# The second depthwise convolution without GpSimd: five jobs on VectorE, one on TensorE

## The chip, the core and the metric

The kernel runs on one core of one Trainium2 chip. A core has TensorE (matmuls), VectorE, ScalarE, GpSimd, and a queue engine (SyncE) that issues DMAs. Each engine works through its own list of instructions in order; semaphores tie the lists together. The metric is the device time of one execution in microseconds (us), smaller is better. All times in this document are measured on the chip.

## The reference

The input is two images of 96 channels of 48 x 48 points. The network has a first layer (a state-space scan between convolutions) and a second layer (a spectral mixer and a quantized feed-forward net). The change lies in the last third of the first layer, where `u` has 192 channels:

```python
t = jax.nn.relu(bn(conv2d(u, c1_w, c1_b), bn1_g, bn1_b, bn1_m, bn1_v))                  # 192 -> 384, 1x1
t = jax.nn.relu(bn(conv2d(t, c2_w, c2_b, groups=2 * E, pad=1), bn2_g, bn2_b, bn2_m, bn2_v))  # 3x3, depthwise
t = conv2d(t, c3_w, c3_b)                                                               # 384 -> 96, 1x1
s = t.mean((2, 3))
s = jax.nn.relu(s @ se1_w.T + se1_b)
s = jax.nn.sigmoid(s @ se2_w.T + se2_b)
return t + t * s[:, :, None, None]
```

The second line is the one at issue: each of 384 channels of two images is convolved with its own 3 x 3 filter, nine taps for each point, in 32-bit floats. Its result goes through bias, batch norm and relu, and then into a 1x1 convolution.

## The kernel before

The program is a row of blocks, each with one list of instructions for every engine and a barrier at its end: `front`, `scan` (most of the time), `gate`, `conv_mlp`, `spectral_in`, `spectral`, `ffn`. The change touches `conv_mlp` alone (lines 958 to 1202).

**Jobs.** 384 channels are three tiles of 128, and there are two images, so the convolution has six jobs, each 128 partitions by 2304 points; jobs 0 to 2 belong to image 0, jobs 3 to 5 to image 1. A job's input lies in `xpad`, with a border of zeros, so that each tap is a shifted window of the same tile (`window`, line 996). The results go to `acc`: `c_acc` for image 0, and for image 1 `s.ysum`, which up to then is the input of the up projection.

**Up projection.** TensorE (`up`, line 1021) works job by job in `up_order`, six pieces of 384 columns for each, two 32-bit matmuls for a piece, into four PSUM banks in turn. ScalarE (`up_relu`, line 1081) evacuates each piece with batch norm and relu into `xpad`. TensorE may only be four pieces ahead of it.

**The convolution, three ways.** VectorE has jobs 0, 1 and 3 whole: the first tap is a multiplication (line 1186), the other eight multiply a window by the tap's weight and add the running sum (line 1189, one instruction for each tap, each behind the one before). GpSimd has job 2 and the first 32 of 48 image rows of job 4: ScalarE makes each product (`products`, line 1091, two buffers `c_prod`), GpSimd adds it to the sum (line 1016). VectorE takes the other 16 rows of job 4. TensorE has job 5 (`convolve`, line 1033): nine matmuls with diagonal matrices for each piece, once all jobs have been up-projected; ScalarE evacuates them (`convolved_relu`, line 1114).

**What follows.** ScalarE applies batch norm and relu to each finished job in place (`relu`, line 1101), job 4 in six pieces. TensorE (`down`, line 1045) sums the three tiles of an image into three PSUM banks in turn, six pieces for an image; ScalarE (`down_bias`, line 1121) evacuates them and adds up each piece. VectorE sums the pieces (line 1194), TensorE and ScalarE do the small gate with its sigmoid (lines 1068, 1157, 1070, 1160), and VectorE scales the image and adds the input (line 1200).

**Order.** The order on each engine is written out by hand; on ScalarE (lines 1128 to 1160) products, relus and evacuations are interleaved, and a wait of one holds all behind it. VectorE starts a job when the evacuations of its `xpad` are counted (line 1180), image 1 only when all six jobs are up-projected, as its results overwrite the up projection's input.

Of the kernel before, what the change touches and what calls it, by code (L numbers as in the profile page):

```python
# [22 lines left out]
ALU = mybir.AluOpType  # L23
ACT = mybir.ActivationFunctionType
AX = mybir.AxisListType

B, C, H, W = 2, 96, 48, 48
L = H * W
T = B * L
E, N, R, K = 192, 16, 6, 4  # L30
EM = 128
# [4 lines left out]
NPIECE = L // PIECE  # L36
# [48 lines left out]
def rows(ap):  # L85
    return ap.rearrange("p (h w) -> p h w", w=W)
# [850 lines left out]
CV_B1, CV_BN1, CV_W, CV_B2, CV_BN2, CV = 0, 1, 5, 14, 15, 19  # L937
# [20 lines left out]
def conv_mlp(nc, d, s):  # L958
# [4 lines left out]
    with ExitStack() as ctx:  # L963
        sb = lambda name, shape, dt=F32: ctx.enter_context(nc.sbuf_tensor(name, shape, dt))
        sem = s.sem
        n_m = 2 * E // EM
# [3 lines left out]
        xpad = sb("c_xpad", [EM, B * n_m, PADW * PADW])  # L970
        acc0 = sb("c_acc", [EM, n_m, L])
        acc = lambda job: acc0[:, job, :] if job < n_m else s.ysum[:, job - n_m, :]
        prod = sb("c_prod", [EM, 2, L])
        diag = sb("c_diag", [EM, 9, EM])
        x = sb("c_x", [C, B, L])
        part = sb("c_part", [C, B, NPIECE])
# [2 lines left out]
        scale = sb("c_scale", [C, B])  # L979
        ps = ctx.enter_context(nc.psum_tensor("c_ps", [128, 8, BANK], F32))  # L980
        diag_done = sem("c_diag_done")
        prod_done, prod_added, pe_conv_done = sem("c_prod_done"), Count(sem("c_prod_added")), sem("c_pe_conv_done")
        x_in = sem("c_x_in")
        pads_zero, aff_step = sem("c_pads_zero"), Count(sem("c_aff_step"))
        aff_std, up_done, up_evac = sem("c_aff_std"), sem("c_up_done"), sem("c_up_evac")
# [3 lines left out]
            sem("c_pool_done"), sem("c_se_mm"), sem("c_se_act"), sem("c_scale_done"), sem("c_x1_done"))  # L989
        block = ctx.enter_context(nc.Block())  # L990
        jobs = [(b, m) for b in range(B) for m in range(n_m)]
        pool_jobs, pe_job = (2, 4), 5
        dve_jobs = [0, 1, 3]
        up_order = [2, 0, 1, 3, 4, 5]
        pool_rows = (H, H - 16)
        window = lambda job, q, y0=0, n=H: padded(xpad[:, job, :])[:, y0 + q // 3:y0 + q // 3 + n, q % 3:q % 3 + W]

        @block.sync
# [4 lines left out]
        @block.gpsimd  # L1003
        def _(pool):
            pad = xpad[:, :, :].rearrange("p j (h w) -> p j h w", w=PADW)
            for edge in (pad[:, :, 0, :], pad[:, :, PADW - 1, :], pad[:, :, 1:PADW - 1, 0], pad[:, :, 1:PADW - 1, PADW - 1]):
                nc.gpsimd.memset(edge, 0.0).then_inc(pads_zero, 1)

            for r, job in enumerate(pool_jobs):
                cols = slice(0, W * pool_rows[r])  # L1010
                for q in range(1, 9):
                    pool.wait_ge(prod_done, 9 * r + q + 1)
                    if q > 1:
                        pool.wait_ge(prod_added.sem, prod_added.n)
                    a = prod[:, 0, cols] if q == 1 else acc(job)[:, cols]
                    prod_added.inc(nc.gpsimd.tensor_tensor(acc(job)[:, cols], a, prod[:, q % 2, cols], ALU.add))
            pool.wait_ge(prod_added.sem, 16)

        @block.tensor
        def _(pe):  # L1020
# [51 lines left out]
        @block.scalar  # L1072
        def _(act):

            act.wait_ge(vec_in, 16)
            for q, col in enumerate((CV_BN1 + 3, CV_BN2 + 3)):
                nc.scalar.activation(aff[:, :, q, 0], cvec[:, :, col], ACT.Sqrt, bias=s.eps[:, 0:1]).then_inc(aff_std, 1)
            act.wait_ge(aff_step.sem, 4)
            act.wait_ge(pads_zero, 4)

            def up_relu(r):
                job = up_order[r]
                m = job % n_m
                for j in range(NPIECE):
                    i = r * NPIECE + j
                    act.wait_ge(up_done, i + 1)
                    nc.scalar.activation(padded(xpad[:, job, :])[:, 1 + 8 * j:9 + 8 * j, 1:1 + W],
                                         rows(ps[:, i % 4, 0:PIECE]), ACT.Relu, scale=aff[:, m, 0, 0:1],
                                         bias=aff[:, m, 0, 1:2]).then_inc(up_evac, 1)

            def products(r, q):

                job, n = pool_jobs[r], pool_rows[r]
                act.wait_ge(up_evac, NPIECE if r == 0 else NPIECE * len(jobs))
                if r or q >= 2:
                    act.wait_ge(prod_added.sem, 8 * r + (0 if q < 2 else max(q - 2, 1)))
                m = job % n_m
                nc.scalar.activation(rows(prod[:, q % 2, 0:W * n]), window(job, q, 0, n), ACT.Copy,
                                     scale=cvec[:, m, CV_W + q:CV_W + q + 1]).then_inc(prod_done, 1)

            def relu(job, j=None):

                b, m = jobs[job]
                if job in pool_jobs:
                    act.wait_ge(prod_added.sem, 8 * (pool_jobs.index(job) + 1))
                    if job == pool_jobs[1]:
                        act.wait_ge(conv_done, len(dve_jobs) + 1)
                else:
                    act.wait_ge(conv_done, dve_jobs.index(job) + 1)
                a = acc(job) if j is None else acc(job)[:, j * PIECE:(j + 1) * PIECE]  # L1110
                nc.scalar.activation(a, a, ACT.Relu, scale=aff[:, m, 1, 0:1],
                                     bias=aff[:, m, 1, 1:2]).then_inc(conv_relu[b], 1)

            def convolved_relu(j):
                b, m = jobs[pe_job]
                act.wait_ge(pe_conv_done, j + 1)
                i = len(jobs) * NPIECE + j
                nc.scalar.activation(acc(pe_job)[:, j * PIECE:(j + 1) * PIECE], ps[:, i % 4, 0:PIECE],
                                     ACT.Relu, scale=aff[:, m, 1, 0:1], bias=aff[:, m, 1, 1:2]).then_inc(up_evac, 1)

            def down_bias(b):
                for j in range(NPIECE):
                    i = b * NPIECE + j
                    act.wait_ge(down_done, i + 1)
                    nc.scalar.activation(s.x1[:, b, j * PIECE:(j + 1) * PIECE], ps[0:C, 4 + i % 3, 0:PIECE], ACT.Identity,
                                         bias=se_b[:, 0:1], accum_out=part[:, b, j:j + 1]).then_inc(down_evac, 1)

            act.wait_ge(se_in, 48)
            for r in range(len(jobs)):
                up_relu(r)  # L1130
                for q in range(2 * r, min(2 * r + 2, 9)):
                    products(0, q)
            relu(0)
            convolved_relu(0)
            relu(2)
            products(1, 0)
            products(1, 1)
            convolved_relu(1)
            products(1, 2)
            relu(1)  # L1140
            products(1, 3)
            convolved_relu(2)
            products(1, 4)
            convolved_relu(3)
            products(1, 5)
            products(1, 6)
            convolved_relu(4)
            products(1, 7)
            convolved_relu(5)
            products(1, 8)  # L1150
            relu(3)
            down_bias(0)
            for j in range(NPIECE):
                relu(4, j)
            down_bias(1)
            act.wait_ge(se_mm, 1)
            nc.scalar.activation(hidden[:, :], ps[0:E // 4, 7, 0:B], ACT.Relu, scale=1.0 / L,
                                 bias=se_b[0:E // 4, 1:2]).then_inc(se_act, 1)
            act.wait_ge(se_mm, 2)
            nc.scalar.activation(scale[:, :], ps[0:C, 7, 8:8 + B], ACT.Sigmoid, bias=se_b[:, 2:3]).then_inc(se_act, 1)  # L1160

        @block.vector
        def _(dve):
# [11 lines left out]
            for q in range(9):  # L1175
                nc.vector.tensor_scalar(diag[:, q, :], ident[:, :], cvec[:, pe_job % n_m, CV_W + q:CV_W + q + 1], None,
                                        ALU.mult).then_inc(diag_done, 1)
            for r, job in enumerate(dve_jobs + [pool_jobs[1]]):
                b, m = jobs[job]
                dve.wait_ge(up_evac, NPIECE * (r + 2) if b == 0 else NPIECE * len(jobs))  # L1180
                y0 = pool_rows[1] if job in pool_jobs else 0
                out = rows(acc(job))[:, y0:H]
                for q in range(9):
                    w = cvec[:, m, CV_W + q:CV_W + q + 1]
                    if q == 0:
                        tap.inc(nc.vector.tensor_scalar(out, window(job, q, y0, H - y0), w, None, ALU.mult))
                    else:
                        dve.wait_ge(tap.sem, tap.n)
                        tap.inc(nc.vector.scalar_tensor_tensor(out, window(job, q, y0, H - y0), w, out,  # L1189
                                                               ALU.mult, ALU.add))  # L1190
                dve.wait_ge(tap.sem, tap.n)
                dve.sem_inc(conv_done, 1)
            dve.wait_ge(down_evac, B * NPIECE)
            nc.vector.tensor_reduce(pooled[:, :], part[:, :, :], AX.X, ALU.add).then_inc(pool_done, 1)
            dve.wait_ge(se_act, 2)
# [509 lines left out]
class State:  # L1705
# [5 lines left out]
    def sem(self, name):  # L1711
        return self.ctx.enter_context(self.nc.semaphore(name))
# [158 lines left out]
```

## Time and profile before

| | us |
|---|---|
| median of 3 runs | 2522.25 (2516.12 to 2527.44) |
| profiled execution | 2522.44 |
| span of its trace | 2520.5 |
| busy: TensorE, VectorE, ScalarE, GpSimd | 2131.5, 2076.5, 1814.7, 1571.3 |
| `conv_mlp`, in the trace | 1965.4 to 2141.4 |
| its last VectorE tap ends | 2118.0 |

Times in the rows are counted from the start of the span. An engine that is busy does not for that reason set the end: what counts is which wait ends last in a stretch. Small differences between engines' clocks and modelled ends of matmuls are part of the trace. An instruction's duration in a group is the mean of the group where the row says so. PEclk is the clock that TensorE was granted, 1.00 being its full 2.4 GHz.

### The profile page before, as it was taken

To read this page: it belongs to the slowest core of one execution; us is meant where nothing else is said; L and a number is where in the kernel's file an instruction comes from. 1 tells how busy PE (TensorE), PEld (TensorE's weight loads), DVE (VectorE), ACT (ScalarE), POOL (GpSimd) and SP (SyncE) were. 2 spreads that over 40 slices of the span, in tenths; PEclk is the share of its full clock that TensorE was granted. 3 is DMA by queue.
4 is the path that set the end of the run, shared out by engine and by line. 5 is a ranking of instruction groups with operands and counts; after the bars stand their busy time and mean duration, and the time that the engine had idled before them with its cause. 6 is when DMAs were issued, how large, how long until landed. Compare 5 with 4: busy or idle time off the path is not lost. (4 is left out here: it accounts for less than half of the span.)

```text
span 2520.5 us, 31667 instructions
## 1 busy us (share of the span) xinstructions
PE 2131.5 (85%) x8970; PEld 1308.2 (52%) x8970; DVE 2076.5 (82%) x5328; ACT 1814.7 (72%) x2425; POOL 1571.3 (62%) x1387
## 2 busy tenths in 40 slices
PE   6588888888888898889888888988878783699995
PEld 3245555545555554555555455555545441499972
DVE  7389999999999999999999999999983696733336
ACT  2298888888888888988888888888954543333336
POOL 3567887778788777878877887787772553000001
PEclk9689999999999999999999999999999996799996
DMA  2331122212112221211222121121101100103010
GB/s 66 128 67 41 35 54 48 46 35 58 41 37 54 48 44 35 58 41 37 54 47 45 35 58 41 38 54 37 29 12 52 28 1 0 37 1 78 1 49 29
DMA packets 229025, 107.04 MB, mean 42 GB/s; under 512 B 193379, under 2 KB 224923, under 8 KB 227416
## 3 DMA queue, kind: packets, MB, share of 16 engines
q1 hardware_dynamic: 228576, 104.36, 17.6%
q8 instruction: 78, 1.28, 0.2%
q14 instruction: 91, 0.75, 0.1%
q0 software_dynamic: 112, 0.53, 0.1%
q10 hardware_dynamic: 168, 0.12, 0.0%
HBM read 74.74 MB, written 30.21 MB: 42 GB/s over the span
## 5 line engine op out<-in xcount | busy, mean ns | idle before, releaser
L481 PE MATMUL n_ps_s<-s_u,s_tri 123*123 123x384 f32 (+1 forms) x2432 | 1071.1, 529 | 154.2 <-DVE s_u L773 151.7
L773 DVE SCALAR_TENSOR_TENSOR s_u<-s_phi,n_bc,n_ps_s 123x192 f32<-123x192 f32 x2432 | 886.3, 405 | 82.5 <-PE n_ps_s L481 82.5
L763 DVE SCALAR_TENSOR_TENSOR s_u<-s_u,n_bc,n_ps_x 122x192 f32<-122x192 f32 x2432 | 887.1, 405 | 8.7 <-ACT s_u L569 4.8
L671 POOL TENSOR_TENSOR n_half<-s_u 122x384 f32<-122x384 f32 x608 | 613.2, 1020 | 301.5 <-DVE s_u L773 296.1
L552 ACT ACTIVATE s_phi<-n_ps_z 123x512 f32<-123x512 f32 x912 | 530.2, 596 | 140.7 <-PE n_ps_z L451 136.4
L481 PEld LDWEIGHTS n_ps_s<-s_u,s_tri 123*123 123x123 f32 (+1 forms) x2432 | 377.6, 193 | 393.2 <-issue 201.6
L564 ACT ACTIVATE s_u<-s_phi,s_eps 122x1024 f32<-122x1024 f32 x456 | 522.3, 1145 | 0.0
L569 ACT ACTIVATE s_u<-s_u 122x1024 f32<-122x1024 f32 x456 | 465.6, 1058 | 0.0
L451 PEld LDWEIGHTS n_ps_z<-n_ad,n_z 96*123 96x123 bf16 x1824 | 244.9, 144 | 340.7 <-issue 168.5
L451 PE MATMUL n_ps_z<-n_ad,n_z 96*123 96x256 bf16 x1824 | 363.8, 292 | 33.5 <-ACT s_phi L552 13.0
L675 POOL TENSOR_TENSOR n_half<-n_half 122x384 f32<-122x384 f32 x304 | 320.0, 1053 | 11.9
L1662 POOL TENSOR_TENSOR s_x<-s_x,q_y 96x512 f32<-96x512 f32 x9 | 10.5, 1169 | 360.8 <-ACT q_y L1655 360.8
L509 PEld LDWEIGHTS n_ps_y<-s_ident,n_quad 122*128 122x128 f32 x1216 | 149.4, 194 | 27.5 <-POOL n_quad L683 7.3
L683 POOL TENSOR_TENSOR n_quad<-n_half 122x384 f32<-122x384 f32 x152 | 152.1, 1001 | 11.9
L509 PE MATMUL n_ps_y<-s_ident,n_quad 122*128 122x122 f32 x1216 | 149.6, 277 | 6.7 <-POOL n_quad L683 6.7
L1506 ACT ACTIVATE p_v<-p_ps 96x384 f32<-96x384 f32 x48 | 41.9, 873 | 126.2 <-PE p_ps L1427 82.4
L1521 DVE COPY p_v<-p_ps 96x384 f32<-96x384 f32 x48 | 41.3, 860 | 89.3 <-PE p_ps L1427 45.2
L467 PE MATMUL n_ps_z<-n_dbc,s_wdt 12*128 12x488 f32 (+1 forms) x120 | 70.3, 699 | 27.5 <-ACT n_dt L541 25.9
L644 POOL TENSOR_TENSOR s_low<-n_dt,n_xg 128x1464 f32<-128x1464 f32 (+1 forms) x19 | 58.9, 3100 | 37.0 <-ACT n_dt L541 36.7
L1189 DVE SCALAR_TENSOR_TENSOR c_acc<-c_xpad,s_cvec,c_acc 128x2304 f32<-128x2304 f32 x16 | 80.7, 5045 | 0.6
L784 DVE TENSOR_TENSOR_SCAN n_dt<-n_dt,n_cum_last 128x488 f32<-128x488 f32 (+1 forms) x48 | 60.3, 1260 | 18.4 <-POOL s_low L644 18.4
L1427 PE MATMUL p_ps<-s_f,s_hri 96*96 96x192 f32 x384 | 65.6, 336 | 10.8 <-PEq L1263 10.8
(210 smaller groups left out, 2393.6 us busy)
## 6 DMA issues: line engine op xcount, KB each, us to landing
n_z<-zc_scratch SPq DMA_DIRECT2D x912, 45.8 KB, 2.6
zc_scratch<-n_parts SPq DMA_DIRECT2D x48, 366.0 KB, 3.0
n_xg<-xi_scratch SPq DMA_DIRECT2D x15, 732.0 KB, 4.5
s_tw<-in_tw SPq DMA_DIRECT2D x8, 648.0 KB, 4.7
xi_scratch<-s_phi SPq DMA_DIRECT2D x3, 1152.0 KB, 4.2
xi_scratch<-s_u SPq DMA_DIRECT2D x3, 1152.0 KB, 8.2
p_ti<-in_ti SPq DMA_DIRECT2D x8, 432.0 KB, 3.7
zc_scratch<-n_parts SPq DMA_DIRECT2D x12, 274.5 KB, 2.7
```

Source lines behind the costliest of these rows:

```text
L451: mm = nc.tensor.matmul(ps_z[0:ROWS + 1, i % 2, h * N * DE:(h + 1) * N * DE], zt[:, a % ZR, pos, :], ad[:, a // KSTEPS % 2, gd, :], start= ...
L481: nc.tensor.matmul(ps_s[0:ROWS + 1, i % 3, 0:2 * E], s.tri[0:n, :], xs[0:n, j % B, p * 2 * E:(p + 1) * 2 * E], start=True, stop=True).then ...
L509: mm = nc.tensor.matmul(ps_y[:, t * ROWS:(t + 1) * ROWS], src, unit, start=(a == 0), stop=(a == len(srcs) - 1))
L552: nc.scalar.activation(phi[0:ROWS + 1, j % PR, q * BANK:(q + 1) * BANK], ps_z[0:ROWS + 1, at["z", j, q] % 2, :], ACT.Exp, scale=-1.0).then ...
L564: nc.scalar.activation(gs[0:ROWS, j % 2, wide(h)], phi[0:ROWS, j % PR, wide(h)], ACT.Ln, bias=s.eps[0:ROWS, 1:2]).then_inc(log_done, 1)
L569: nc.scalar.activation(gs[0:ROWS, j % 2, wide(h)], gs[0:ROWS, j % 2, wide(h)], ACT.Exp, scale=-1.0).then_inc(g_done, 1)
L671: p_.tensor_tensor(half[:, i, :], x[:, 0:2 * E], x[:, 2 * E:4 * E], ALU.add).then_inc(halved, 1)
L675: half_step.inc(p_.tensor_tensor(half[:, i, :], half[:, i, :], half[:, i + 1, :], ALU.add))
L683: p_.tensor_tensor(quad[:, j % B, :, lo:lo + E], two(0), two(2), ALU.add).then_inc(quad_done, 1)
L763: ins = v_.scalar_tensor_tensor(by_gd(xs[0:ROWS, j % B, n * E:(n + 1) * E]), by_state(gs[0:ROWS, j % 2, :], n), scalar(j, ROWS, 0, n), by_ ...
L773: ins = v_.scalar_tensor_tensor(by_gd(xs[0:ROWS + 1, j % B, n * E:(n + 1) * E]), by_state(phi[0:ROWS + 1, j % PR, :], n), scalar(j, ROWS + ...
L1189: tap.inc(nc.vector.scalar_tensor_tensor(out, window(job, q, y0, H - y0), w, out, ALU.mult, ALU.add))
```

## The change

GpSimd keeps only the zeroing of `xpad`'s border. VectorE has jobs 0 to 4, eight taps each; the first tap of each is a ScalarE Copy with the weight as its scale (`start_taps`), which VectorE waits for. Job 4 is convolved in three strips of 16 rows, each with all its eight taps and a signal of its own, so that ScalarE's relu can follow in pieces. TensorE keeps job 5, which is up-projected fourth. ScalarE's order is written anew, with the sigmoid's table loaded ahead of the last relus.

```diff
-        prod = sb("c_prod", [EM, 2, L])
...
-        pool_jobs, pe_job = (2, 4), 5
-        dve_jobs = [0, 1, 3]
-        up_order = [2, 0, 1, 3, 4, 5]
-        pool_rows = (H, H - 16)
+        pe_job, last_job, CUT = 5, 4, 3
+        dve_jobs = [0, 1, 2, 3, 4]
+        up_order = [0, 1, 2, 5, 3, 4]
...
-            for r, job in enumerate(pool_jobs):
-                cols = slice(0, W * pool_rows[r])
-                for q in range(1, 9):
-                    pool.wait_ge(prod_done, 9 * r + q + 1)
-                    if q > 1:
-                        pool.wait_ge(prod_added.sem, prod_added.n)
-                    a = prod[:, 0, cols] if q == 1 else acc(job)[:, cols]
-                    prod_added.inc(nc.gpsimd.tensor_tensor(acc(job)[:, cols], a, prod[:, q % 2, cols], ALU.add))
-            pool.wait_ge(prod_added.sem, 16)
+            pool.wait_ge(pads_zero, 4)
...
-            def products(r, q):
...
+            def start_taps(job):
+
                 m = job % n_m
-                nc.scalar.activation(rows(prod[:, q % 2, 0:W * n]), window(job, q, 0, n), ACT.Copy,
-                                     scale=cvec[:, m, CV_W + q:CV_W + q + 1]).then_inc(prod_done, 1)
+                act.wait_ge(up_evac, NPIECE * (len(jobs) if job >= n_m else up_order.index(job) + 1))
+                nc.scalar.activation(rows(acc(job)), window(job, 0), ACT.Copy,
+                                     scale=cvec[:, m, CV_W:CV_W + 1]).then_inc(first_tap, 1)
...
+                act.wait_ge(conv_done, job + 1 if j is None else last_job + 1 + j * CUT // NPIECE)
...
             act.wait_ge(se_in, 48)
-            for r in range(len(jobs)):
+            for r in range(3):
                 up_relu(r)
-                for q in range(2 * r, min(2 * r + 2, 9)):
-                    products(0, q)
+                start_taps(up_order[r])
+            up_relu(3)
+            up_relu(4)
             relu(0)
+            up_relu(5)
+            relu(1)
+            start_taps(3)
+            start_taps(4)
             convolved_relu(0)
+            convolved_relu(1)
             relu(2)
-            products(1, 0)
...
+            for j in range(2, NPIECE):
+                convolved_relu(j)
             relu(3)
             down_bias(0)
+            act.preload_act_table_set("sigmoid_and_others")
             for j in range(NPIECE):
-                relu(4, j)
+                relu(last_job, j)
             down_bias(1)
...
+            for r, job in enumerate(dve_jobs):
+                m = job % n_m
+                dve.wait_ge(first_tap, r + 1)
+                cuts = CUT if job == last_job else 1
+                for cut in range(cuts):
+                    y0, n = cut * H // cuts, H // cuts
+                    out = rows(acc(job))[:, y0:y0 + n]
+                    for q in range(1, 9):
+                        if q > 1:
+                            dve.wait_ge(tap.sem, tap.n)
+                        tap.inc(nc.vector.scalar_tensor_tensor(out, window(job, q, y0, n),
+                                                               cvec[:, m, CV_W + q:CV_W + q + 1], out,
                                                                ALU.mult, ALU.add))
-                dve.wait_ge(tap.sem, tap.n)
-                dve.sem_inc(conv_done, 1)
+                    dve.wait_ge(tap.sem, tap.n)
+                    dve.sem_inc(conv_done, 1)
```

## Rows read from the trace of the kernel before

**Rows 1.** Busy time by stretch, the stage: length, each engine's busy time (instructions).

```profile
core 0: us, PE busy (x) PEld busy (x) DVE busy (x) ACT busy (x) POOL busy (x), PEclk, DMA share, GB/s
...
1965.40:2141.40 176.00, 115.18 (x328) 62.73 (x328) 142.50 (x59) 82.34 (x100) 96.22 (x20) 0.84 0.04 10
```

**Rows 2.** VectorE in order of time: start, us, instruction, count, idle before.

```profile
1982.72 2.15 DVE L1186 TENSOR_SCALAR c_acc<-c_xpad,s_cvec 128x2304 f32<-128x2304 f32 x1 [11.71 <-ACT c_xpad L1087]
1984.91 53.92 DVE L1189 SCALAR_TENSOR_TENSOR c_acc<-c_xpad,s_cvec,c_acc 128x2304 f32<-128x2304 f32 x8
...
2109.57 8.40 DVE L1189 SCALAR_TENSOR_TENSOR s_ysum<-c_xpad,s_cvec,s_ysum 128x768 f32<-128x768 f32 x8
```

**Rows 3.** GpSimd in order of time, its adds of job 2.

```profile
1978.60 5.06 POOL L1016 TENSOR_TENSOR c_acc<-c_prod 128x2304 f32<-128x2304 f32 x1 [11.42 <-ACT c_prod L1098]
1986.05 50.36 POOL L1016 TENSOR_TENSOR c_acc<-c_acc,c_prod 128x2304 f32<-128x2304 f32 x7 [2.39 <-ACT c_prod L1098]
```

**Rows 4.** VectorE's groups by form: 2018 to 2025, 2040 to 2043.2, whole stage.

```profile
L1189 DVE SCALAR_TENSOR_TENSOR c_acc<-c_xpad,s_cvec,c_acc 128x2304 f32<-128x2304 f32 x2 | 14.6, 7304 | 0.1
...
L1189 DVE SCALAR_TENSOR_TENSOR c_acc<-c_xpad,s_cvec,c_acc 128x2304 f32<-128x2304 f32 x2 | 5.2, 2620 | 0.1
...
L1189 DVE SCALAR_TENSOR_TENSOR c_acc<-c_xpad,s_cvec,c_acc 128x2304 f32<-128x2304 f32 x16 | 80.7, 5045 | 0.6
```

**Rows 5.** ScalarE in order of time, beside the free taps.

```profile
2041.70 2.30 ACT L1111 ACTIVATE c_acc<-c_acc,c_aff 128x2304 f32<-128x2304 f32 x1
```

**Rows 6.** VectorE and GpSimd in order of time in the first depthwise convolution.

```profile
33.27 21.20 DVE L293 SCALAR_TENSOR_TENSOR s_ysum<-f_xpad,s_evec,s_ysum 128x2304 f32<-128x2304 f32 x8
54.62 1.48 DVE L289 TENSOR_SCALAR s_ysum<-f_xpad,s_evec 128x2304 f32<-128x2304 f32 x1 [0.15 <-DVE s_ysum L293]
...
56.83 5.92 POOL L217 COPY s_u<-s_phi 128x2304 f32<-128x2304 f32 x1 [24.81 <-ACT s_phi L183]
```

**Rows 7.** ScalarE in order of time: an evacuation, two products, one product.

```profile
1973.49 0.67 ACT L1087 ACTIVATE c_xpad<-c_ps,c_aff 128x384 f32<-128x384 f32 x1 [0.62 <-PE c_ps L1030]
1974.19 4.33 ACT L1098 ACTIVATE c_prod<-c_xpad,s_cvec 128x2304 f32<-128x2304 f32 x2
...
1999.86 2.22 ACT L1098 ACTIVATE c_prod<-c_xpad,s_cvec 128x2304 f32<-128x2304 f32 x1 [5.09 <-POOL c_acc L1016]
```

**Rows 8.** TensorE in order of time, up projection: two pieces, and one after a pause.

```profile
1966.83 0.81 PE L1029 MATMUL c_ps<-s_ysum,s_c 128*128 128x384 f32 x2
...
1977.15 0.81 PE L1029 MATMUL c_ps<-s_ysum,s_c 128*128 128x384 f32 x2
...
2002.70 1.65 PE L1029 MATMUL c_ps<-s_ysum,s_c 128*128 128x384 f32 x2 [6.00 <-ACT c_xpad L1087]
```

**Rows 9.** ScalarE in order of time, from image 0's bias passes to the sigmoid.

```profile
2111.08 0.56 ACT L1125 ACTIVATE s_low<-c_ps,s_se_b 96x384 f32<-96x384 f32 x1
...
2120.11 0.19 ACT L1125 ACTIVATION_READ_ACCUMULATOR s_low<-c_ps,s_se_b 96x1 f32 x1
2120.20 3.68 ACT L1111 ACTIVATE s_ysum<-s_ysum,c_aff 128x384 f32<-128x384 f32 x6
...
2133.33 0.19 ACT L1125 ACTIVATION_READ_ACCUMULATOR s_low<-c_ps,s_se_b 96x1 f32 x1
...
2134.40 1.28 ACT L1160 ACT_TABLE_LOAD   x1
```

**Rows 10.** TensorE in order of time, down projection and gate; VectorE's last two instructions.

```profile
2111.88 7.72 PE L1054 MATMUL c_ps<-c_acc,s_c 128*96 128x384 f32 x18 [33.95 <-ACT s_low L1125]
2120.99 11.82 PE L1054 MATMUL c_ps<-s_ysum,s_c 128*96 128x384 f32 x36 [1.40 <-issue]
...
2134.43 0.33 PE L1070 MATMUL c_ps<-c_hidden,s_se 48*96 48x2 f32 x2 [0.35 <-ACT c_hidden L1157]
...
2136.18 5.14 DVE L1200 SCALAR_TENSOR_TENSOR s_low<-s_low,c_scale,c_x 96x2304 f32<-96x2304 f32 x2
```

**Rows 11.** Busy time by stretch, as rows 1: after a pause; the convolution of TensorE.

```profile
2002.70:2006.00 3.30, 3.30 (x5) 1.84 (x6) 3.30 (x1) 1.97 (x4) 3.30 (x1) 0.50 0.00 0
...
2031.65:2066.80 35.15, 35.07 (x108) 20.29 (x108) 34.72 (x10) 10.14 (x7) 13.37 (x3) 1.00 0.00 1
```

More of the change, by code:

```diff
@@ L981, in conv_mlp @@
         diag_done = sem("c_diag_done")
-        prod_done, prod_added, pe_conv_done = sem("c_prod_done"), Count(sem("c_prod_added")), sem("c_pe_conv_done")
+        first_tap, pe_conv_done = sem("c_first_tap"), sem("c_pe_conv_done")
         x_in = sem("c_x_in")
@@ L1089, in up_relu @@
                                          bias=aff[:, m, 0, 1:2]).then_inc(up_evac, 1)
-            def products(r, q):
[L1093 to L1096, printed above, removed]
+            def start_taps(job):
                 m = job % n_m
-                nc.scalar.activation(rows(prod[:, q % 2, 0:W * n]), window(job, q, 0, n), ACT.Copy,
-                                     scale=cvec[:, m, CV_W + q:CV_W + q + 1]).then_inc(prod_done, 1)
+                act.wait_ge(up_evac, NPIECE * (len(jobs) if job >= n_m else up_order.index(job) + 1))
+                nc.scalar.activation(rows(acc(job)), window(job, 0), ACT.Copy,
+                                     scale=cvec[:, m, CV_W:CV_W + 1]).then_inc(first_tap, 1)
             def relu(job, j=None):
                 b, m = jobs[job]
[L1104 to L1109, printed above, removed]
+                act.wait_ge(conv_done, job + 1 if j is None else last_job + 1 + j * CUT // NPIECE)
                 a = acc(job) if j is None else acc(job)[:, j * PIECE:(j + 1) * PIECE]
@@ L1128, in _ @@
             act.wait_ge(se_in, 48)
-            for r in range(len(jobs)):
+            for r in range(3):
                 up_relu(r)
-                for q in range(2 * r, min(2 * r + 2, 9)):
-                    products(0, q)
+                start_taps(up_order[r])
+            up_relu(3)
+            up_relu(4)
             relu(0)
+            up_relu(5)
+            relu(1)
+            start_taps(3)
+            start_taps(4)
             convolved_relu(0)
+            convolved_relu(1)
             relu(2)
-            products(1, 0)
[L1137 to L1150, printed above, removed]
+            for j in range(2, NPIECE):
+                convolved_relu(j)
             relu(3)
             down_bias(0)
+            act.preload_act_table_set("sigmoid_and_others")
             for j in range(NPIECE):
-                relu(4, j)
+                relu(last_job, j)
             down_bias(1)
@@ L1177, in _ @@
                                         ALU.mult).then_inc(diag_done, 1)
[L1178 to L1187, printed above, removed]
-                        dve.wait_ge(tap.sem, tap.n)
-                        tap.inc(nc.vector.scalar_tensor_tensor(out, window(job, q, y0, H - y0), w, out,
+            for r, job in enumerate(dve_jobs):
[10 more added lines that the diff above has]
+                                                               cvec[:, m, CV_W + q:CV_W + q + 1], out,
                                                                ALU.mult, ALU.add))
-                dve.wait_ge(tap.sem, tap.n)
-                dve.sem_inc(conv_done, 1)
+                    dve.wait_ge(tap.sem, tap.n)
+                    dve.sem_inc(conv_done, 1)
             dve.wait_ge(down_evac, B * NPIECE)
```

## The prediction, made before the result was known

> **What bounds the kernel now.** I read four views in this order: busy time by stretch, VectorE and GpSimd in order of time, groups by form for the two speeds of one instruction, and ScalarE and TensorE in order of time for the two ends of the stage. The stage of the second depthwise convolution takes 176 us, VectorE is busy in 142.5 of it and GpSimd in 96.2 [rows 1]. From 1982.72 to 2117.97 us VectorE works without a real gap: four jobs of nine taps, the last of 16 image rows only (its ends and two of its groups of taps are shown). Then follow ScalarE, the down projection, the small gate and the final sum, until 2141.32 [rows 2, 9, 10]. So VectorE's tap chain and the short tail set the time, and the reader is to see that one and the same tap has two prices. With GpSimd's adds beside it (one after the other at 50.36/7 = 7.19 us) a tap over 2304 elements took 7.30 us; in a stretch where GpSimd waits for a product, 2.62 us [rows 3, 4]. In the first conv of the program, where GpSimd sat idle for the 24.81 us up to 56.83, eight taps took 21.20 us, 2.65 each with their gaps [rows 6]. While the free taps ran, ScalarE did a relu of 2304 elements from SBUF into SBUF [rows 5], and TensorE its convolution at a granted clock of 1.00, its 2.4 GHz level [rows 11], so neither shares what GpSimd and VectorE share.
>
> **The change, part by part.**
>
> *Start of the chain.* ScalarE ends the evacuation of the first up-projection job and starts a Copy with scale at 1974.19 [rows 7], now the first tap of job 0. It takes 2.22 us [rows 7], and I add 0.04 for the wake-up: VectorE starts at 1976.45, 6.3 us earlier than at present, and its own first tap (2.15 us there [rows 2]) is gone. The nine diagonal matrices for TensorE's job come before it as now, with no change.
>
> *Four full jobs.* VectorE now has jobs 0 to 3 whole: 32 taps. One job with eight taps costs 54.62 - 33.27 = 21.35 us from first tap to the instruction behind its signal [rows 6]. 4 x 21.35 = 85.4, so the fifth job starts at 2061.85.
>
> *The fifth job in three strips.* 24 taps over 768 elements. The eight that exist now took 8.40 us [rows 2]; with 0.15 for each signal between strips, 3 x 8.40 + 2 x 0.15 = 25.5. The chain ends at 2087.35 in place of 2117.97: 30.6 us earlier, although VectorE takes 1 2/3 jobs more. The strips themselves cost 25.5 - 21.2 = 4.3 us against one uncut job.
> On this price the Trainium skill speaks otherwise ("VectorE: DVE Perf Modes", The TRN2 errata): an SBUF operation of VectorE costs 58 cycles plus one per element at 0.96 GHz, a fixed cost to be amortized over tiles of 512 or more. As an estimate from that page a full tap is 2.46 us and a strip tap 0.86, 0.16 below the rows each, and the 56 taps would end 9 us earlier, at a total of 2477; the measured 2.62 is of the very same instruction, so I go by it.
>
> *ScalarE's new work.* Five first taps of 2.2 us take the place of 18 products. Their cover: the taps of jobs 0, 1, 2 lie between up-projection jobs. An up job takes TensorE 6 x 1.29 = 7.7 us (one piece starts at 1966.83, the eighth after it at 1977.15 [rows 8]), ScalarE needs 6 x 0.67 + 2.2 = 6.2 [rows 7], so TensorE no longer waits for ScalarE, and six jobs end near 1965.47 + 36 x 1.29 = 2011.9. Taps of jobs 1 and 2 are ready by 1992, wanted at 1997.8 and 2019.2. Those of jobs 3 and 4 stand behind the relu of job 1, which waits for VectorE until 2019.1; behind this wait on ScalarE are queued those two taps and TensorE's pieces. They are done by 2026, job 3 starts at 2040.5: 14 us of slack, and a full wait of that kind would move the end one for one.
>
> *TensorE.* Its convolution runs from about 2012.8 (0.9 for the last evacuation, 0.67, and its wake-ups) for 35.1 us [rows 11] to 2048, off the path. The down projection of image 0 waits for the relu of job 2 (2.3 us [rows 5], to 2042.9), stops after three pieces for want of a bank, and goes on behind the relu of job 3 (2064.1); it ends by 2073.3, ScalarE's table load for the sigmoid by 2074.6, 12.8 us before the last strip. This slack hides all of it. Image 1's pieces of strips 1 and 2 are worked off meanwhile, three of the six; the fourth must wait for a bank that only the bias pass behind the last relus frees.
>
> *The tail.* After the last tap: 0.1 us wake-up; two relu pieces at 3.68/6 = 0.61 [rows 9] to 2088.68; the first bias pass and TensorE's wake-up, 2111.88 - 2111.08 = 0.80 [rows 9, 10]; then three pieces and their bias passes. Before, the same three pieces after a TensorE pause took from 2111.88 to 2120.30 (2120.11 + 0.19), 8.42 us, where three pieces at full clock take 3 x 11.82/6 = 5.91 [rows 9, 10]: the clock was down. After the change TensorE pauses for some 8 us ahead of them; a pause of 6.00 us was already followed by a clock of 0.50, its 1.2 GHz level [rows 8, 11]; so I take 8.42: 2097.90. Pooling to final sum took 2133.52 to 2141.32 = 7.80 [rows 9, 10]. The table load leaves it: the sigmoid started at its end, 2135.68, and could have started behind its matmul (2134.43 + 0.33, plus 0.08), a gain of 0.84 and not the load's 1.28. 2097.90 + 6.96 = 2104.86.
>
> *GpSimd's adds, ScalarE's products, the 16-row split* go with all their waits. GpSimd's border memsets stay. The DMAs of the stage are unchanged.
>
> **Sum.** 2141.32 - 2104.86 = 36.5 us. The later stages start from a barrier with the same engines idle and are taken as unchanged. The profiled execution took 2522.44 (span 2520.5), 0.2 from the median of the runs, 2522.25; 2522.4 - 36.5 = 2486.
>
> *Bounds.* The three last pieces: at full clock 5.91 + 0.75 = 6.66, 1.8 us less; at half clock throughout 11.82 + 0.75, 4.1 more. The table: if a load comes back in front of the relus, the 0.84 is lost; at most 1.28 is gained. Copy taps, their wake-ups and the barriers: 1 either way. Taps: nothing below 2.62 is in the rows; 2.70 would add 40 x 0.08 = 3 (24 strip taps count as 8). The runs of before lie 11 us apart, so 5 us either way for the comparison. Together 2476 to 2497.
>
> **Rivals.**
> *TensorE becomes the bound.* The clock does fall to half behind pauses [rows 8, 11]. If the convolution ran at half clock it would last 70.2 us, to 2083; 12 pieces of down projection at 1.97 add 23.6, then 0.7 and 6.96: 2114.3, a total of 2495; with the down projection at half clock too, 2519. Against it: the pauses of before followed ScalarE's double products, which are gone, and without pauses the clock was 1.00 [rows 11].
> *Slower: VectorE's taps stay dear.* If the high price came not from GpSimd but from ScalarE or TensorE beside it, five jobs in a row on VectorE would be worse than the split. At the mean of 5.05 us [rows 4] the 40 full-tap equivalents cost 40 x 2.43 = 97 us more: 2583. It decides from 2.62 + 36.5/40 = 3.53 us a tap. For it: the mean stands at 5.05, and ScalarE and TensorE are busy in those stretches too. Against it: the free taps with both of them at work [rows 4, 5, 11].
> The Trainium skill ("SBUF — State Buffer", Who interferes with whom) has the rule beside this: VectorE with two SBUF inputs and GpSimd lock each other out of a shared port for a whole instruction, and PE and ACT never wait. The trace agrees: 2.62 and the 5.06 us of an add that ran mostly alone [rows 3] make 7.68, near the 7.30 of a pair.
> *The split gave as much as it cost.* GpSimd does now 1 2/3 jobs that VectorE must take: if a tap cost the same on either side of the change in VectorE time, nothing would be won, 2522. It needs 3.53 us a tap as well; no row between 2.62 and that speaks of a tap without GpSimd.
>
> **How the numbers follow.** Forecast 0.87, its own range 2476 to 2497; TensorE as the bound 0.07 (2495 to 2519); no gain 0.02; slower 0.04. Half a per cent, 12.6 us, is about what a measurement of this kernel can tell from no change. Faster by more than that: 0.87 + 0.07, less a little at 2510 and above, 0.93; within it 0.03; slower 0.04. The range goes down to 2475 and up to 2501, for part of the TensorE case.
>
> **What would show it.** Right: taps over 2304 elements at 2.62 and strip taps near 1.02, the first at about 11 us into the stage; the last strip's end near 122 us into it and the stage some 139.5 us long; no table load ahead of the sigmoid; TensorE at 1.00 through up projection and convolution. Wrong: taps above 3 us, gaps on VectorE before job 3, or TensorE's last pieces not waiting for ScalarE.

## The result, and the profile after

The changed kernel took 2486.76 us in the median of four runs (2484.16 to 2488.07), the kernel before 2521.27 beside it: a ratio of 0.9863 (95% interval 0.9844 to 0.9882), 34.5 us less. A later set of runs gave 0.9861 (0.9848 to 0.9874). Forecast were 2486 and a gain of 36.5.

First the stage by stretch, in columns as in [rows 1]: the whole of it, then the stretch from the end of TensorE's convolution until it goes on with the fourth piece of image 0's down projection.

```profile
core 0: us, PE busy (x) PEld busy (x) DVE busy (x) ACT busy (x) POOL busy (x), PEclk, DMA share, GB/s
1960.21:2100.36 140.15, 112.59 (x328) 61.94 (x328) 117.08 (x79) 60.91 (x87) 1.75 (x4) 0.90 0.05 13
...
2042.70:2059.90 17.20, 5.96 (x19) 2.78 (x18) 16.81 (x9) 3.67 (x5) 0.00 (x0) 0.75 0.00 0
```

176 us have become 140, with GpSimd down from 96 us to 1.75 and VectorE from 142.5 to 117 although it has more of the convolution. In the second stretch TensorE works for 6 of 17 us, on three pieces, and then waits. VectorE in order of time, the answer to [rows 2]:

```profile
1971.22 63.88 DVE L1163 SCALAR_TENSOR_TENSOR c_acc<-c_xpad,s_cvec,c_acc 128x2304 f32<-128x2304 f32 x24 [5.43 <-ACT c_acc L1084]
2035.62 46.84 DVE L1163 SCALAR_TENSOR_TENSOR s_ysum<-c_xpad,s_cvec,s_ysum 128x2304 f32<-128x2304 f32 x32 [0.51 <-DVE c_acc L1163]
2093.49 0.16 DVE L1169 TENSOR_REDUCE c_pooled<-c_part 96x2 f32<-96x12 f32 x1 [11.04 <-ACT s_low L1106]
```

VectorE starts 11.0 us into the stage and taps without a gap but for 0.51 us ahead of job 3; the last tap ends at 2082.46. The price of one tap in the last two jobs, by form, answers [rows 4]:

```profile
L1163 DVE SCALAR_TENSOR_TENSOR s_ysum<-c_xpad,s_cvec,s_ysum 128x768 f32<-128x768 f32 x24 | 24.5, 1019 | 1.2
L1163 DVE SCALAR_TENSOR_TENSOR s_ysum<-c_xpad,s_cvec,s_ysum 128x2304 f32<-128x2304 f32 x8 | 21.0, 2619 | 0.8 <-DVE c_acc L1163 0.5
```

All 32 full taps take 2.62 us, all 24 strip taps 1.02. The tail, ScalarE and TensorE in order of time, answers [rows 9, 10]:

```profile
2082.54 1.30 ACT L1092 ACTIVATE s_ysum<-s_ysum,c_aff 128x384 f32<-128x384 f32 x2 [7.24 <-DVEq L1167]
2083.75 0.56 ACT L1106 ACTIVATE s_low<-c_ps,s_se_b 96x384 f32<-96x384 f32 x1
...
2093.27 0.19 ACT L1106 ACTIVATION_READ_ACCUMULATOR s_low<-c_ps,s_se_b 96x1 f32 x1
```
```profile
2071.32 7.71 PE L1043 MATMUL c_ps<-s_ysum,s_c 128*96 128x384 f32 x18 [2.83 <-issue]
2084.55 8.21 PE L1043 MATMUL c_ps<-s_ysum,s_c 128*96 128x384 f32 x18 [5.52 <-ACT s_low L1106]
```

TensorE waits 5.52 us for ScalarE's first bias pass before the last three pieces; this wait was forecast, with some 8 us. From its start at 2084.55 to the end of the last bias pass at 2093.46 it is 8.91 us.

The gain inside the stage is 175.89 - 140.15 = 35.7 us in three parts: VectorE's taps start 6.3 us earlier in the stage, the chain from its start to its last tap is 24.0 us shorter (135.25 to 111.24), and what follows it is 5.4 us shorter (23.35 to 17.90). The two spans differ by 39.0; the other 3.3 us lie in stages that were not touched (the stage is reached 5.2 us earlier, and 1.9 us more lie behind it).

That the chain is shorter although it holds more work can be added up from the taps. Before, its instructions behind job 0 were these:

```profile
2038.98 1.42 DVE L1186 TENSOR_SCALAR c_acc<-c_xpad,s_cvec 128x2304 f32<-128x2304 f32 x1
2040.44 27.30 DVE L1189 SCALAR_TENSOR_TENSOR c_acc<-c_xpad,s_cvec,c_acc 128x2304 f32<-128x2304 f32 x8
2067.89 1.42 DVE L1186 TENSOR_SCALAR s_ysum<-c_xpad,s_cvec 128x2304 f32<-128x2304 f32 x1
2069.34 39.43 DVE L1189 SCALAR_TENSOR_TENSOR s_ysum<-c_xpad,s_cvec,s_ysum 128x2304 f32<-128x2304 f32 x8
2108.92 0.62 DVE L1186 TENSOR_SCALAR s_ysum<-c_xpad,s_cvec 128x768 f32<-128x768 f32 x1
```

The full taps of jobs 0, 1 and 3 took 53.92 [rows 2], 27.30 and 39.43 us, 120.65 in all; eight full taps at 2.62 with their gaps take 21.20, as they do in the first convolution [rows 6], so three jobs 63.60. The dear taps thus cost 57.0 us, and the four first taps on VectorE 5.6. The new work is 38.0: a job of 21.20 and two more strips of 8.40. 57.0 + 5.6 - 38.0 is 24.6, and 0.6 us of longer gaps between the jobs and strips leave the 24.0.

### The profile page after: what moved, and what is told of

Read it like the earlier page. It is cut to its first block and busy times, and to the rows that moved or that the text cites. A ratio compares the mean times of both kernels' runs of the same rounds, so it can differ in the third digit from the quotient of the medians.

```text
span 2481.5 us, 31625 instructions
## 1 busy us (share of the span) xinstructions
PE 2128.1 (86%) x8970; PEld 1307.4 (53%) x8970; DVE 2051.9 (83%) x5348; ACT 1793.3 (72%) x2412; POOL 1477.1 (60%) x1371
```

## The experiments

The theory: an addition on GpSimd and a two-input tap on VectorE cannot go on at once, so that each tap beside GpSimd cost 7.3 us and not 2.6, and taking GpSimd out pays more than the 1 2/3 jobs that VectorE takes over. The rival: the gain came from the rest of the change (the new order on ScalarE, the lost product waits, the first taps on ScalarE, the strips, the table). The first experiments put GpSimd work back beside an otherwise unchanged kernel, the next ones undo one part each. Up to the repeats at the end each is a single run, so what counts is the stage in its trace and not the total alone. The lengths of the stage are from the start of ScalarE's first table load (with which the stage begins) to the end of VectorE's last instruction.

**GpSimd additions put back, feeding nothing.**

```diff
+            for i in range(2):
+                link(pool, scr_step, nc.gpsimd.memset(scr[:, i, :], 0.0))
+            pool.wait_ge(first_tap, 1)
+            for i in range(16):
+                link(pool, scr_step, nc.gpsimd.tensor_tensor(scr[:, 0, :], scr[:, 0, :], scr[:, 1, :], ALU.add))
```

`scr` is a scratch tile of its own, and `link` lets each instruction wait for the one before.

> The changed kernel with 16 GpSimd additions of 128 x 2304 elements over a scratch tile beside VectorE's taps, from the first tap on; nothing waits for them and the output is the same. Theory (GpSimd's reads and VectorE's two-input taps exclude each other): 16 full taps of 7.3 us in place of 2.62, the chain about 16 x 4.68 = 75 us longer, some 2561 us in all. Rival (the gain came from the new order on ScalarE, the lost product waits and the earlier start): taps stay at 2.62, total within 5 us of 2487.

Measured: 2564.39 us, stage 215.2. Groups by form in the stretch 1985 to 2000 of this run, then VectorE and GpSimd in order of time:

```profile
L1169 DVE SCALAR_TENSOR_TENSOR c_acc<-c_xpad,s_cvec,c_acc 128x2304 f32<-128x2304 f32 x3 | 21.9, 7295 | 0.1
L1012 POOL TENSOR_TENSOR c_scr<-c_scr 128x2304 f32<-128x2304 f32 x3 | 21.8, 7255 | 0.2
```
```profile
1973.37 138.35 DVE L1169 SCALAR_TENSOR_TENSOR c_acc<-c_xpad,s_cvec,c_acc 128x2304 f32<-128x2304 f32 x24 [3.72 <-ACT c_acc L1090]
...
1973.49 117.24 POOL L1012 TENSOR_TENSOR c_scr<-c_scr 128x2304 f32<-128x2304 f32 x16 [5.16 <-ACT c_acc L1090]
```

The price of 7.3 us is back in full, on a scratch tile that shares no data with the taps. 24 taps take 138.35 in place of 63.88: 74.5/16 = 4.65 us for each addition. In the same stretch ScalarE's first tap kept its 2.22 us and TensorE's matmuls their 0.486. The rival is out as an account of the main part: all of the new order is in this kernel, and it is slower than the kernel before.

**GpSimd that only writes, and GpSimd that reads one input.** The memsets start with the first tap, the copies as the additions did.

```diff
+            for i in range(54):
+                link(pool, scr_step, nc.gpsimd.memset(scr[:, 0, :], 0.0))
```

> The changed kernel with 54 GpSimd memsets of 128 x 2304 elements beside the taps, about 2 us each, 108 us in all: GpSimd is as busy as in the run with additions but only writes. If reading is what collides: taps at 2.62 us, total within 5 us of 2487. If any GpSimd work collides: taps of 4 to 7 us, 40 to 80 us more.

```diff
+            for i in range(16):
+                link(pool, scr_step, nc.gpsimd.tensor_copy(scr[:, 0, :], scr[:, 1, :]))
```

> The changed kernel with 16 GpSimd copies of 128 x 2304 elements (one input from SBUF) beside the taps. If any GpSimd read from SBUF excludes a two-input tap for its whole length: taps above 4 us while the copies run, tens of us more. If only two-input additions do: taps at 2.62, about 2487.

With memsets 2486.69 us, stage 140.25; with copies 2512.86. By form, the memsets with their taps, then a stretch of the copies with theirs:

```profile
L1010 POOL MEMSET c_scr<- 128x2304 f32 x54 | 109.1, 2020 | 12.4 <-ACT c_acc L1088 9.4
...
L1167 DVE SCALAR_TENSOR_TENSOR c_acc<-c_xpad,s_cvec,c_acc 128x2304 f32<-128x2304 f32 x24 | 62.8, 2619 | 6.5 <-ACT c_acc L1088 5.4
```
```profile
L1012 POOL COPY c_scr<-c_scr 128x2304 f32<-128x2304 f32 x5 | 21.7, 4348 | 5.4 <-ACT c_acc L1090 5.1
L1169 DVE SCALAR_TENSOR_TENSOR c_acc<-c_xpad,s_cvec,c_acc 128x2304 f32<-128x2304 f32 x4 | 17.4, 4340 | 0.1
```

GpSimd busy for 109 us cost the taps nothing as long as it only wrote; one read took a tap to 4.34 and two to 7.30. The chain of 24 taps grew to 91.20 us with the copies, (91.20 - 63.88)/16 = 1.71 for each. So what VectorE pays for is GpSimd's reading, and not its being busy or its writing. The Trainium skill's rule ("SBUF — State Buffer", Who interferes with whom), that a VectorE instruction with two SBUF inputs contends with a GpSimd instruction that reads SBUF and not with one that only writes, agrees with all three runs.

**One piece for job 4 in place of three strips.**

```diff
-        pe_job, last_job, CUT = 5, 4, 3
+        pe_job, last_job, CUT = 5, 4, 1
```

> Job 4 in one piece in place of three strips (CUT = 1), nothing else. By the prediction's term the tap chain ends 4.3 us earlier (25.4 becomes 21.2). After it ScalarE has six relu pieces and six bias passes and TensorE six pieces of down projection, at first with its clock down: from the last tap to the last bias pass 13.3 us or, with a cold first piece, 15.5, in place of 11.0. So the stage is 0 to 2 us shorter: the strips gain nothing. Rival (strips are worth their fixed cost because they hide the down projection): the stage gets longer by 3 us or more.

Measured: 2486.63 us, stage 140.17. VectorE and TensorE in order of time:

```profile
2037.97 42.54 DVE L1163 SCALAR_TENSOR_TENSOR s_ysum<-c_xpad,s_cvec,s_ysum 128x2304 f32<-128x2304 f32 x16 [0.51 <-DVE c_acc L1163]
...
2081.41 13.72 PE L1043 MATMUL c_ps<-s_ysum,s_c 128*96 128x384 f32 x36 [10.20 <-issue]
```

VectorE's last two jobs take 42.54 in place of 46.84, the 4.3 us that the strips were said to cost; TensorE then does six pieces behind the last tap, at a clock that is low at first, and the stage is as long as with strips, to 0.02 us. The strips gained nothing as they stand.

**TensorE kept busy in the last pause.**

```diff
+                    if i == 8:
+                        for _ in range(8):
+                            nc.tensor.matmul(ps[0:C, 7, 0:PIECE], c3[:, 0, :], acc(0)[:, 0:PIECE], start=True, stop=True)
```

> Eight extra matmuls of 384 columns into a free bank behind the third piece of image 1's down projection, where TensorE paused 5.5 us; nothing else. If the clock after the pause is why the last three pieces took 8.9 us from TensorE's start to the end of the last bias pass: now 6.7, the stage 2 us shorter. Rival (the three pieces are held by ScalarE's bias passes): still 8.5 or more, or longer by what the extra matmuls overrun.

Measured: 2484.18 us, stage 137.96. Busy time by stretch, the changed kernel's last three pieces, then this one's three stretches (before the pause, the extra matmuls, the last three pieces):

```profile
2084.55:2088.70 4.15, 4.15 (x7) 2.01 (x8) 0.00 (x0) 0.98 (x4) 0.00 (x0) 0.50 0.02 4
2088.70:2093.00 4.30, 4.06 (x12) 1.68 (x11) 0.00 (x0) 1.54 (x5) 0.00 (x0) 0.97 0.00 0
```
```profile
2074.50:2082.00 7.50, 7.44 (x18) 3.68 (x19) 7.14 (x8) 1.86 (x3) 0.00 (x0) 0.77 0.01 2
2082.10:2087.40 5.30, 5.30 (x18) 2.48 (x16) 3.09 (x4) 2.01 (x5) 0.00 (x0) 1.00 0.00 0
2087.40:2093.50 6.10, 6.01 (x19) 2.82 (x18) 0.00 (x0) 2.35 (x9) 0.00 (x0) 1.00 0.00 0
```

With no pause the granted clock stays at 1.00, its 2.4 GHz level, and start of TensorE to end of the last bias pass is 6.72 us (2087.40 to 2094.12) in place of 8.91. The stage is 2.2 us shorter; its total alone would not tell that from the spread of the runs.

**The table load, and the first taps.** Without the early load (`act.preload_act_table_set` taken out):

> The changed kernel without the early load of the sigmoid's table. The prediction's term: the load of 1.28 us comes back ahead of the sigmoid and the stretch from the last bias pass to the final sum grows by 0.84 us; no change elsewhere. Rival: the whole 1.28 us is lost, or nothing.

2487.6 us, stage 141.37; the load stands ahead of the sigmoid again, and the stretch from the last bias pass to the end of the final sum is 7.80 us in place of 6.90: 0.90 lost. The stage is 1.2 us longer, as the last three pieces took 9.23 us here. With the first taps back on VectorE:

```diff
-                nc.scalar.activation(rows(acc(job)), window(job, 0), ACT.Copy,
-                                     scale=cvec[:, m, CV_W:CV_W + 1]).then_inc(first_tap, 1)
+                act.sem_inc(first_tap, 1)
...
+                    tap.inc(nc.vector.tensor_scalar(out, window(job, 0, y0, n), cvec[:, m, CV_W:CV_W + 1], None, ALU.mult))
```

> VectorE makes the first taps itself again (a multiplication, 1.42 us for a full job and 0.62 a strip), ScalarE makes none. VectorE starts 2.2 us earlier and has 4 x 1.45 + 3 x 0.65 = 7.7 us more: the chain ends 5.5 us later, the stage is 5.5 us longer. Rival (ScalarE's Copy only moves the work, and its place in ScalarE's order costs as much): within 2 us of the changed kernel.

2491.58 us, stage 146.25: 6.1 us longer. The last tap ends 127.5 us into the stage in place of 122.3, 5.2 later, and the last three pieces took 9.77 us in place of 8.91.

**Both kernels again.**

> The changed kernel itself, beside the version above on the same chip: 2486 us, ratio to the kernel before 0.986. Its taps of 2304 elements at 2.62 us whatever the run; the stage 140 us long. If the 5 us by which its first profile was earlier at the stage's start came from the change, they come again; if from run to run, the start lies near 1965.

> The kernel before once more, for a second profile: 2521 us, its stage 176 us. Open is why the profiles of the changed kernel reach the stage 2 to 5 us earlier than the one profile of before and take 1 to 4 us more behind it, where nothing was changed. If that is from run to run, this profile lies among the others (stage from 1960 to 1965, 380 to 384 us behind it); if the change does it, it repeats 1965 and 379.

The changed kernel: 2487.74 us, stage 140.45, reached at 1961.76, and 383.5 us from its end to the end of the span. The kernel before: 2521.69, stage 175.91, reached at 1961.15, 382.3 behind it. So the early start and the longer rest of the first comparison come from run to run, and the stage's 35.4 to 35.8 us are the change.

**A version that beats both.** The changed kernel leaves TensorE idle or slow from 2048.7 on while VectorE works off jobs 3 and 4. Here TensorE also convolves the last 16 rows of job 4 (nine more diagonal matrices), VectorE has strips of 24 and 8 rows, and ScalarE's bias passes stand between the relus.

```diff
-        pe_job, last_job, CUT = 5, 4, 3
+        pe_job, last_job, strips = 5, 4, ((0, 24), (24, 8))
+        pe_pieces = [(pe_job, j) for j in range(NPIECE)] + [(last_job, 4), (last_job, 5)]
+        down_order = [(0, j) for j in range(NPIECE)] + [(1, j) for j in (4, 5, 0, 1, 2, 3)]
...
+            down_bias(0, 1)
             relu(3)
-            down_bias(0)
+            down_bias(1, 6)
             act.preload_act_table_set("sigmoid_and_others")
-            for j in range(NPIECE):
+            for j in range(3):
                 relu(last_job, j)
-            down_bias(1)
+            down_bias(6, 8)
+            relu(last_job, 3)
+            down_bias(8, 12)
```

> Built on the changed kernel: TensorE also convolves the last 16 rows of job 4 (two pieces behind job 5), VectorE has 24 and 8 rows of it, and ScalarE's bias passes stand between the relus, so the bank wait is gone. From the rows after the change: TensorE's convolution ends at 2042.9 + 11.7 and its twelve pieces of down projection run on without a pause, to about 2078; VectorE ends at 2057 + 17 = 2074. The last bias pass ends near 2079 in place of 2093.5: 14 us gained, 2472 us. Rival (TensorE becomes the bound at a lower clock, or the new order holds ScalarE): less than 5 us gained.

Measured: 2470.48 us in the median of five runs, ratio to the kernel before 0.9792 (0.9778 to 0.9805), against 0.9861 for the changed kernel in the same set. Busy time by stretch, the stage and TensorE from its convolution on:

```profile
1961.56:2086.65 125.09, 117.13 (x364) 66.53 (x364) 110.70 (x80) 60.30 (x87) 1.75 (x4) 0.99 0.06 15
2009.00:2079.00 70.00, 69.87 (x216) 38.85 (x216) 64.26 (x35) 25.88 (x40) 0.00 (x0) 1.00 0.00 1
```

The stage is 15.1 us shorter than after the change. TensorE is busy for 69.87 of 70 us at a clock of 1.00 and ends last; VectorE is busy for 64.26 of them. Several parts differ from the changed kernel, and no run takes them one by one.

## Why the prediction was right, and the term that was too small

| step | forecast | measured |
|---|---|---|
| first tap, from the stage's start | 11.0 | 11.01 |
| full tap, strip tap | 2.62, 1.02 | 2.62, 1.02 |
| start of the chain to its last tap | 110.9 | 111.24 |
| last tap to the stage's end | 17.5 | 17.90 |
| of it, last three pieces of TensorE | 8.42 | 8.91 |
| gain from the table load | 0.84 | 0.90 |
| gain in the stage (first comparison, repeat) | 36.5 | 35.7, 35.5 |
| total | 2486 | 2486.76, 2487.74 |

That the total came within 1 us of the forecast is in part luck: the four runs of the kernel before lie 11 us apart. What bears the forecast out is the stage, where the gain was 0.8 to 1.0 us smaller. The terms named for the range add up to 8.2 us down and 13.9 up, where it has 10 and 11, so it is a judgement and not their sum.

*The tap chain.* Right, and for the reason given: the additions, copies and memsets show that GpSimd's reading made the high price. 0.36 us of the chain is a wait of 0.51 ahead of job 3 where other jobs have 0.15. A gap there was named as a sign of being wrong; this is not the one meant, as the first tap of job 3 had long been done. It stands in the same place in all runs with this order of taps, ahead of job 2 in the faster version, and nowhere when VectorE makes the first taps; no run here settles what it is.

*ScalarE's new work and TensorE's convolution.* Hidden, as said. The taps of jobs 3 and 4 were done by 2020.4, 15 us before job 3 began, and ScalarE still waited 7.24 us for the last strip. TensorE ran its convolution in 35.07 us.

*The tail.* Here a term was too small: the last three pieces took 8.91 and not 8.42 us, the row of another pause. The mechanism was the one named, a clock at half after a pause, and the run without the pause shows it. But the loss of a pause is not a constant: in the profiles with this pause the pieces took 8.91 to 9.77 us (9.21 in the second profile of the changed kernel, 2086.10 to 2095.31). The pause itself was 5.52 us and not some 8, because the three pieces ahead of it also ran at a low clock for a part and took 7.71.

*The other price of a tap.* The row of the Trainium skill ("VectorE: DVE Perf Modes", The TRN2 errata) from which the estimate of 2.46 and 0.86 us came is not borne out: taps of 2304 and 768 elements in the changed kernel, and of 1152 and 384 in the faster version, took 2.62, 1.02, 1.42 and 0.62, which is 1.04 ns per element and about 0.22 us fixed. The same section of the Trainium skill says that this row is too low for a single operation and that the fixed part was measured at some 150 cycles; by that the estimate would have been 2.56 and 0.96, nearer and still 0.06 short. Its advice to amortize a fixed part over larger tiles does hold in direction: with 0.22 us the strips cost as much as they saved.

*Rivals.* TensorE as the bound: not in the change, though it is the bound of the faster version, at full clock. Dear taps, and a split that gave as much as it cost: both needed 3.53 us a tap, and with ScalarE and TensorE at work beside them the taps took 2.62. Sixteen additions left on GpSimd would have made the kernel slower than before (2564.39 us); with sixteen copies some 10 us of the gain remained (2512.86).

## What to carry to other kernels

Before dividing one elementwise job between VectorE and GpSimd, look in the trace for the same VectorE instruction with and without GpSimd beside it: here a tap and an addition side by side cost 7.3 us, where VectorE does two taps in 5.2, so the help was a loss. Compare instructions of one form only, as a group's mean hides the two prices. Give the rest to an engine that reads for itself (TensorE with diagonal matrices, ScalarE for a first tap), and keep TensorE from pausing right before the end.

## What the runs showed of the hardware that was not expected

A GpSimd copy with one input from SBUF took a two-input tap from 2.62 to 4.34 us, an addition to 7.30; 54 memsets took nothing from it. The diagonal matrices are the other way round: nine small multiplications with one SBUF input besides the weight took 1.85 us, and 3.55 in the run with additions, where GpSimd's two memsets of the scratch tile ran beside them:

```profile
1966.09 3.55 DVE L1157 TENSOR_SCALAR c_diag<-s_ident,s_cvec 128x128 f32<-128x128 f32 x9
...
1964.16 4.17 POOL L1009 MEMSET c_scr<- 128x2304 f32 x2
```

And TensorE's clock was low after a pause of 2.83 us, shorter than the 6.00 of the prediction: in the changed kernel the mean granted clock was 0.61 from 2071.30 to 2074.00, right behind it, and three pieces of down projection took 7.71 us, where three at full clock took 5.97. The trace of the kernel before had such a row too, 7.74 us behind a pause of 3.47.

```profile
2071.30:2074.00 2.70, 2.69 (x5) 1.23 (x6) 2.54 (x3) 0.52 (x2) 0.00 (x0) 0.61 0.00 0
```
